# Bounding the loads under way and reordering them, in a graph aggregation followed by a gated expert layer

### What is the reference?

```python
def gnn(cur, inc):
    mask = inc > 0
    head = mask.astype(inc.dtype)
    head = head / jnp.maximum(jnp.sqrt(jnp.sum(head * head, -1, keepdims=True)), 1e-12)
    inc = inc + head
    return (inc @ cur) / jnp.sum(inc, -1, keepdims=True)

def ffn(x):                      # rows of 256
    gates = softmax(x @ W_gate + b_gate)
    thr = sigmoid(x @ W_thr + b_thr) * 0.25
    adapted = gates - thr
    weights = adapted * (adapted >= 0)
    weights = weights / (sum of weights, or 1 where that is 0)
    ex_out = einsum('td,edf->etf', x, W_exp) + b_exp[:, None, :]
    return einsum('etf,te->tf', ex_out, weights)

x = x + gnn(layernorm(x), adj)
x = x + ffn(layernorm(x))
```

### Which lines change?

A bound on loads in flight and another order.

Every large load now waits until the third load before it has landed (`IN_FLIGHT`). The x of chunk k + 2 is asked for right behind the adjacency of chunk k (before, x of chunk k came just ahead of the adjacency of chunk k). The weight quarters are asked for at other chunks, and the last one behind all chunks. The tiles and the core's own rows move by a chunk or so. ScalarE splits the adjacency of chunk k + 1 behind the normalisation of chunk k, and VectorE takes the low part of the adjacency ahead of the statistics. The warm-up of TensorE has 26 matmuls (36 before).

```diff
--- before.py
+++ after.py
@@ -76,13 +76,14 @@
 LAST = len(EXPERTS) - 1
 
 
-TILE_LOAD_AT = (3, 4, 5, 6)
-W_LOAD_AT = (2, 6, 10, 13)
+TILE_LOAD_AT = (2, 4, 5, 7)
+W_LOAD_AT = (3, 8, 13)
+IN_FLIGHT = 3
 OTHERS_LOAD_AT = 7
-OWN_LOAD_AT = 12
+OWN_LOAD_AT = 11
 SIGNS_AT = (3, 5, 6, 7)
-W_HIGH_AT = (3, 7, 11, 14)
-W_LOW_AT = (3, 7, 11, 14)
+W_HIGH_AT = (4, 9, 14)
+W_LOW_AT = (4, 9, 14)
 COUNT_JOINED_AT = 7
 BOUND_JOINED_AT = 9
 INVERSE_JOINED_AT = 11
@@ -94,7 +95,7 @@
 GATE_LOW_AT = 8
 B_HIGH_AT = 9
 B_LOW_AT = 12
-WARM_UP = 36
+WARM_UP = 26
 TURN_AT = (24, 28)
 BIAS_AFTER = (2, 2, 2, 0)
 
@@ -295,28 +296,44 @@
 
         @block.sync
         def _(sp):
+            under_way = []
+
+            def load(to, source, landed):
+
+                if len(under_way) >= IN_FLIGHT:
+                    sp.wait_ge(under_way[-IN_FLIGHT], 16)
+                sp.dma_start(to, source).then_inc(landed, 16)
+                under_way.append(landed)
+
             def load_x(k):
                 if k >= X_RING:
                     sp.wait_ge(xn_lo_ready, k - X_RING + 1)
-                sp.dma_start(x_landing(k), x_all[:, k, :]).then_inc(x_landed[k], 16)
+                load(x_landing(k), x_all[:, k, :], x_landed[k])
 
             def load_adj(k):
                 if k >= ADJ_RING:
                     sp.wait_ge(adj_lo_ready, k - ADJ_RING + 1)
                     sp.wait_ge(mask_ready, k - ADJ_RING + 1)
-                sp.dma_start(arrived(k), adj_shared[:, k, :]).then_inc(adj_landed[k], 16)
+                load(arrived(k), adj_shared[:, k, :], adj_landed[k])
 
             def load_tile(i):
-                sp.dma_start(arrived(CHUNKS + i), adj_joined[:, i, :]).then_inc(adj_landed[CHUNKS + i], 16)
+                load(arrived(CHUNKS + i), adj_joined[:, i, :], adj_landed[CHUNKS + i])
 
             def load_w(q):
                 if q > 0:
                     sp.wait_ge(w_lo_ready, q)
-                sp.dma_start(w_in[:, :], w_quarter(w_exp, q)).then_inc(w_landed[q], 16)
-
+                load(w_in[:, :], w_quarter(w_exp, q), w_landed[q])
+
+            load_x(0)
             for k in range(CHUNKS):
-                load_x(k)
                 load_adj(k)
+                if k == 0:
+                    load_x(1)
+                if 0 < k < CHUNKS - 1:
+                    if k == 1:
+                        load_x(2)
+                    if k + 2 < CHUNKS:
+                        load_x(k + 2)
                 if k in W_LOAD_AT:
                     load_w(W_LOAD_AT.index(k))
                 if k in TILE_LOAD_AT:
@@ -329,7 +346,8 @@
                     sp.dma_start(gate_raw[:, :, 0:NG], gate).then_inc(gate_landed, 16)
                     sp.dma_start(gate_bias[:, :], gate_b.to_broadcast([P, NG])).then_inc(gate_b_landed, 16)
                 if k == OWN_LOAD_AT:
-                    sp.dma_start(x1[:, :, :], x_own).then_inc(own_landed, 16)
+                    load(x1[:, :, :], x_own, own_landed)
+            load_w(W_QUARTERS - 1)
             for g in range(G):
                 sp.wait_ge(combined, combined_by(EXPERTS.index((g, PAIRS - 1))))
                 sp.dma_start(out[:, g, :], x1[:, g, :]).then_inc(stored, 16)
@@ -470,9 +488,11 @@
 
             act.wait_ge(const_step, 2)
             nc.scalar.activation(table_out[:, :], sign_bias[:, :], ACT.Exp)
+            high(0)
             for k in range(CHUNKS):
                 normalise_x(k)
-                high(k)
+                if k + 1 < CHUNKS:
+                    high(k + 1)
                 if k in W_HIGH_AT:
                     w_high(W_HIGH_AT.index(k))
                 if k in SIGNS_AT:
@@ -482,6 +502,7 @@
                 if k == B_HIGH_AT:
                     b_high()
             high(CHUNKS)
+            w_high(W_QUARTERS - 1)
             high(CHUNKS + 1)
             for g in BATCHES[0]:
                 count_of(g)
@@ -705,13 +726,16 @@
 
             nc.vector.memset(idle_in, 0.0).then_inc(idle_zeroed, 1)
             statistics_x(0)
-            statistics_x(1)
             for k in range(CHUNKS):
                 masks(k)
-                if k + 2 < CHUNKS:
+                low(k)
+                if k == 0:
+                    statistics_x(1)
+                elif k + 2 < CHUNKS:
                     statistics_x(k + 2)
                 low_x(k)
-                low(k)
+                if k == 0:
+                    statistics_x(2)
                 if k in W_LOW_AT:
                     w_low(W_LOW_AT.index(k))
                 if k == BOUND_JOINED_AT:
@@ -727,6 +751,7 @@
                 if k == GATE_LOW_AT:
                     gate_low()
             low(CHUNKS)
+            w_low(W_QUARTERS - 1)
             low(CHUNKS + 1)
             bound_counts()
             degree_of(0)
```

### What did one profiled run look like?

The page is one execution under the profiler, slowest core; times in us unless marked ns, Lnnn a source line. Parts: engine busy times, 40 slices in busy tenths (PEclk is TensorE's granted clock), DMA queues, the critical chain, the costliest instruction groups (busy, mean ns, idle before and its releaser), DMA issues.

```text
span 134.7 us, 2595 instructions; the slowest of 8 cores (127.2 to 134.7 us)
## 1 busy us (share of the span) xinstructions
PE 112.0 (83%) x781; PEld 99.0 (73%) x781; DVE 90.8 (67%) x174; ACT 59.8 (44%) x107; POOL 48.5 (36%) x93
## 2 busy tenths in 40 slices
PE   4998846989506999999993858899999999997790
PEld 1344846979406999999993758899998887885680
DVE  1237166494037993589919999955994639889782
ACT  4086709829902999539660649214212060210000
POOL 5346063466006886298606280004542200000000
PEclk9999999999955589999999999999999999999999
DMA  3999999806988358980295000000000000000201
GB/s 85 249 251 228 201 266 404 286 20 141 204 256 256 139 127 195 393 301 4 57 278 210 5 0 2 0 0 5 0 0 0 0 2 2 5 0 0 86 31 39
DMA packets 6957, 15.93 MB, mean 118 GB/s; under 512 B 1160, under 2 KB 1696, under 8 KB 6944
## 3 DMA queue, kind: packets, MB, share of 16 engines
q1 hardware_dynamic: 6944, 15.77, 40.6%
HBM read 15.24 MB, written 0.52 MB: 117 GB/s over the span
## 4 chain that ended last, share of the span: by engine, by line
PE 35%; DVE 23%; DMA 21%; issue 13%; SPq 3%; POOL 2%; DVEq 1%; POOLq 0%
DMA x_in<-x_all 21%; PE bank L868 9%; PE bank L796 5%; DVE x L703 5%; PE bank L798 5%; PE bank L797 5%; PE bank L800 5%; PE bank L801 5%; DVE adj_lo L522 4%; DVE xn_lo L509 3%; DVE scratch L548 2%; DVE adj_tile L553 1%; POOL rstd L380 1%; DVE w_lo L557 1%; SPq L310 1%
## 5 line engine op out<-in xcount | busy, mean ns | idle before, releaser
L796 PE MATMUL bank<-xn_hi,adj_hi 128*128 128x258 f32 x128 | 38.1, 298 | 15.6 <-DVE adj_lo L522 15.6
L796 PEld LDWEIGHTS bank<-xn_hi,adj_hi 128*128 128x128 f32 x128 | 25.0, 195 | 17.6 <-issue 17.5
L798 PE MATMUL bank<-xn_hi,adj_lo 128*128 128x258 f32 x128 | 36.9, 288 | 0.0
L797 PE MATMUL bank<-xn_lo,adj_hi 128*128 128x256 f32 x128 | 36.8, 287 | 0.0
L415 ACT ACTIVATE x_in<-x_in,shift,rstd 128x256 f32<-128x256 f32 x32 | 18.1, 617 | 30.6 <-POOL shift L362 30.4
L505 DVE BATCH_NORM_STATS2 stats<-x_in 128x6 f32<-128x512 f32 x16 | 11.1, 691 | 28.6 <-DMA x_in<-x_all 28.6
L800 PE MATMUL bank<-xn_hi,mask 128*128 128x258 f32 x96 | 27.8, 290 | 0.0
L801 PE MATMUL bank<-xn_lo,mask 128*128 128x256 f32 x96 | 27.6, 288 | 0.0
L798 PEld LDWEIGHTS bank<-xn_hi,adj_lo 128*128 128x128 f32 x128 | 25.0, 196 | 0.0
L797 PEld LDWEIGHTS bank<-xn_lo,adj_hi 128*128 128x128 f32 x128 | 25.0, 196 | 0.0
L357 POOL TENSOR_SCALAR rstd<-stats 128x2 f32<-128x2 f32 x16 | 8.2, 513 | 31.5 <-DVE stats L505 31.1
(11 more groups left out here) (88 smaller groups left out, 143.8 us busy)
## 6 DMA issues: line engine op xcount, KB each, us to landing
adj_in<-adj_shared SPq DMA_DIRECT2D x16, 384.0 KB, 6.2
x_in<-x_all SPq DMA_DIRECT2D x16, 256.0 KB, 6.8
w_in<-w_exp SPq DMA_DIRECT2D x4, 512.0 KB, 5.6
adj_tile<-adj_joined SPq DMA_DIRECT2D x4, 512.0 KB, 10.6
x<-x_own SPq DMA_DIRECT2D x1, 512.0 KB, 7.4
out<-x SPq DMA_DIRECT2D x4, 128.0 KB, 1.9
work<-b_exp SPq DMA_DIRECT2D x3, 8.0 KB
gate_raw<-gate SPq DMA_DIRECT2D x1, 9.0 KB, 5.2
```

The costliest lines, as they stand in the source:

```text
L796: nc.tensor.matmul(agg[g][:, 0:DX], a_hi, x_hi, start=start, stop=False)
L797: nc.tensor.matmul(agg[g][:, 0:D], a_hi, x_lo, start=False, stop=False)
L798: mm = nc.tensor.matmul(agg[g][:, 0:DX], a_lo, x_hi, start=False, stop=stop)
```

### How fast was the old version?

| what | value |
|---|---|
| time, median of 3 runs | 135.16 us (134.35 to 135.33) |
| profiled execution: its own time | 136.26 us |
| its span, slowest core (core 7) | 134.7 us |
| spans of the 8 cores | 127.2 to 134.7 us |
| TensorE matmuls (PE), busy | 112.0 us, 83% |
| VectorE (DVE), busy | 90.8 us, 67% |
| ScalarE (ACT), busy | 59.8 us, 44% |
| GpSimd (POOL), busy | 48.5 us, 36% |
| read from HBM by the core | 15.24 MB |
| chain of waits, largest line | DMA into `x_in`, 21% of the span |

### Faster or slower?

Change in run time: -3.2%.

| | before | changed |
|---|---|---|
| time, median of 4 runs | 134.75 us (134.16 to 135.33) | 130.12 us (129.93 to 131.36) |
| ratio, 95% interval | 1 | 0.9676 (0.9597 to 0.9755) |
| span of the slowest core | 134.7 us (core 7) | 128.5 us (core 0) |
| spans of the 8 cores | 127.2 to 134.7 us | 123.8 to 128.5 us |
| start of the shared groups' counts, per core | 83.9 to 91.3 us | 80.5 to 85.1 us |

The kernel became faster by 4.6 us.

What follows compares the result with a forecast made beforehand. Up to 91.34 us loads feed TensorE: 15.6 us idle plus 2.9 us of clock make 18.5 us, of which 8.7 us kept; 135.16 - 8.7 is about 126.5 us, between 121.0 and 132.5 us.

Steps and rivals of the forecast that it cites:

- The queue that stands still: SyncE's one queue, held at weight quarters (23.50 to 29.04 us, again at 65.31 us), delays x; most of both holds should go.
- Three loads under way: While x loads, at most two later loads share the engines with it, counted as a help; no separate size given.
- the way to a slower kernel: Three loads too few, thinner stream, TensorE pausing at each chunk: idle up a fifth, about 138 us; slower by over 1%: 0.11.
- 8.7 us forecast: The time expected to be kept, up to the shared groups' counts: 135.16 - 8.7 is about 126.5 us.
- a little under half: The share of the 18.5 us expected to be kept, 8.7 us, since 15.24 MB still have to arrive and VectorE limits next.
- 18.5 us: What could come back up to 91.34 us: 15.6 us of TensorE idle time and some 2.9 us of clock.
- its lower clock: In the window from 40 us, 46 matmuls took 8.28 us instead of about 5.4 us, costing some 2.9 us.
- VectorE as the next limit: During the last five chunks VectorE scales and joins the fourth group, so it becomes the next limit; no size given.

### Why was the prediction right in direction and too large in size?

The main cause: the weight quarters are asked for later, at chunks 3, 8 and 13 and behind all chunks. These late quarters, moved alone in the kernel before, took 136.5 us to 129.29 us, ratio 0.9584 (0.9416 to 0.9752). The bound of three loads, part of the same change, works against it: lifted in the changed kernel, the time fell from 130.88 to 125.86 us. The measured 4.6 us (134.75 to 130.12) are what is left: some 4% from the late quarters and some 3% from the other parts (point 7), less some 4% for the bound (5.0 of 130.88 us).

1. **The queue that stands still: right, and by the figures over half of the quarters' gain.** The prediction saw that SyncE, which issues all loads in order, was held at a weight quarter until its buffer was free, and that x behind it came late. Before, SyncE waited 15.5 us for that in three holds, and VectorE 7.36 us at one time for x. With the late quarters kept and 15.0 us of holds put back by hand, the kernel took 133.17 us instead of 129.29 us. It is not the standing as such that costs: amid the chunks SyncE stands 35.8 us in the kernel before, 30.0 us with the late quarters alone and 28.6 us with the holds put back, since it otherwise waits for a free place for the next adjacency. What the hold delays is the x that would be asked for ahead of that wait (x of chunk 7 at 23.32 us with the late quarters alone, at 27.10 us with the holds).

2. **What the argument lacked: the quarters' own place.** Even with those holds put back the late quarters kept a gain, 136.57 to 133.17 us, ratio 0.9826 (0.9745 to 0.9907). That run moved no load against the late quarters, so that gain comes from the later place of the quarters. Why is open: 512 KB less stand ahead of the chunks that are needed first, ScalarE and VectorE split the quarters later, and the holds put back end a little earlier than those of before (the first at 26.68 us instead of 29.04 us). No run parts these.

3. **Three loads under way: the step that failed.** The prediction counted it as a help that at most two later loads share the engines with x, put its cost at nothing, and named the opposite, three loads too few for a full stream, only as the way to a slower kernel. That cost was real, inside a kernel that became faster: in the changed kernel it is 5.0 us. Put alone into the kernel before, the bound gave no gain: 138.95 us, ratio 1.0201 (0.9965 to 1.0437). With it DMA moved 231 GB/s between 12 and 28 us on the slowest core at a busy share of 0.85, without it 278 GB/s at 0.99. A load of x landed sooner, in 4.1 us instead of 10.7 us, but less arrived in all. TensorE's idle time, up to 92 us, for missing parts of x and of the adjacency is 5.9 to 9.3 us with the bound and 3.7 to 6.2 us without it on seven of the eight cores; on the slowest core it is the same (8.9 and 9.6 us), and there it is the lost clock of point 4 that goes. The Trainium skill, page "DMA: Bandwidth & Descriptors", section "Anatomy of one DMA — SWDGE (gpsimd) path", says that a transfer has a fixed cost of about 2 us, most of it the confirmation that the last byte has landed. It is written for transfers that GpSimd issues; here a whole 128 KB store, issued by SyncE behind all loads, took 1.9 us, so the figure does not carry over as it stands, and no run parts a transfer into a fixed and a moving share.

4. **The sum: 8.7 us forecast, 4.6 us measured.** The forecast was "a little under half" of 18.5 us: 15.6 us in which TensorE was idle and 2.9 us for its lower clock. On the slowest core the idle time fell to 8.9 us, so 6.7 us of it came back. The clock gave nothing back: at full pace 86 matmuls take 10.00 us, and in the windows from 30 and from 50 us of the changed kernel 50 took 7.41 us and 59 took 8.62 us, which is 3.4 us too long where the kernel before lost 2.9 us. In the first of these windows TensorE paused for 2.59 us ahead of 34.74 us, and a matmul then came every 0.21 us instead of 0.12, at a granted clock of 0.50 from 35.2 to 38.2 us, the lower of its two levels, 1.2 GHz. Without the bound the granted clock of the slowest core is full in every slice. "A little under half" was a guess at a share, and the share that is to be had was larger: without the bound the kernel gained 10.7 us (136.57 to 125.86, ratio 0.9246, 0.9179 to 0.9314). The bound gave 5.0 us of that back. So the forecast joined two errors of opposite sign, a share that was too small and a bound that cost nothing; that 130.12 us lies no further from 126.5 us is in part luck.

5. **Slowest core and the others.** The 18.5 us were read from the slowest core. Four of the eight cores already reached the counts of the shared groups, the step behind the last chunk, at 83.9 to 84.5 us before, and the changed kernel brought the other four, at 89.3 to 91.3 us, to that level (80.5 to 85.1 us for all). The distance of 7.4 us (91.3 - 83.9) is no measure of what can be had, though: without the bound all cores reach the counts at 74.7 to 80.6 us, ahead of the first core of before.

6. **VectorE as the next limit: the trace agrees, no run shows it.** From 64 to 76 us VectorE of the slowest core is busy 12.00 of 12.00 us, with the bound and without. It does the scaling and joining of the fourth group there. Whether it sets the end was not tried.

7. **The order (x ahead, the engines' order) with the shorter warm-up and the moved tiles** was not run alone. With late quarters alone the ratio was 0.9584 (0.9416 to 0.9752), with all but the bound 0.9246 (0.9179 to 0.9314); so these parts are together worth some 3%, and how they share it stays open. The profiles show their gain on one core only: with late quarters alone seven cores span 118.5 to 122.1 us and one 129.0 us, with all but the bound seven span 118.0 to 121.7 us and the slowest 124.0 us. VectorE's waits for x up to 92 us, 20.9 to 28.7 us over the cores before, are 13.5 to 21.2 us with the late quarters alone and 2.6 to 4.1 us with all but the bound.

### What carries over to other kernels?

Where one queue issues all loads in order, look for the load that waits for a buffer: everything behind it waits too, so ask for it when its buffer is free and the urgent loads are ahead; here that one move gave 4%. Do not count how long the queue stands, but which loads stand behind the wait. Time from issue to landing is not the goal: a bound that cut it from 10.7 to 4.1 us made the kernel 5.0 us slower, while the stream ran thinner (231 instead of 278 GB/s), so time a bound by itself before it is shipped inside a larger change. And read all the cores: a part of a change can help the slowest one alone, and the distance between the first core and the last is no ceiling for the gain.

### What did the hardware show that was not expected?

Three loads of 256 to 512 KB under way did not keep the 16 DMA engines of a core busy with eight cores loading at once: between 12 and 28 us share 0.85 and 231 GB/s on the slowest core (0.79 to 0.87 over the cores), against 0.99 and 278 GB/s (0.98 to 1.01) with as many as the rings allow. And TensorE's clock fell behind a short pause. Timeline of TensorE in the changed kernel (start us, us; idle time ahead of the row in brackets):

```profile
28.37 0.36 PE L821 MATMUL bank<-xn_hi,adj_hi 128*128 128x258 f32 x1 [1.63 <-DVE xn_lo L530]
...
34.74 0.36 PE L821 MATMUL bank<-xn_hi,adj_hi 128*128 128x258 f32 x1 [2.59 <-DVE xn_lo L530]
34.93 0.28 PE L822 MATMUL bank<-xn_lo,adj_hi 128*128 128x256 f32 x1
35.05 0.33 PE L823 MATMUL bank<-xn_hi,adj_lo 128*128 128x258 f32 x1
35.17 0.42 PE L825 MATMUL bank<-xn_hi,mask 128*128 128x258 f32 x1
35.39 0.42 PE L826 MATMUL bank<-xn_lo,mask 128*128 128x256 f32 x1
35.60 0.42 PE L821 MATMUL bank<-xn_hi,adj_hi 128*128 128x258 f32 x1
```

After a pause of 1.63 us and, some matmuls later, one of 2.59 us, TensorE starts at full pace (0.12 us from one matmul to the next) and from 35.17 us on goes on at 0.21 to 0.22 us, its lower level (granted clock 0.50 from 35.2 to 38.2 us), though it is busy again.
